# Query roots of all batches ahead of the loop, a value tile between two exponentials, a moved value copy and a folded rotary scale

### What does this kernel compute?

```python
x = x + _L0_xattn_ref(_layernorm(x, axis=-1), ctx_2048, _lenS2, ...)
x = x + _L0_attn_ref(...)
x = x + _L0_ffn_ref(...)
x = x + _L1_xattn_ref(_layernorm(x, axis=-1), ctx_2048, ..., pos_BxS2, itok_BxS_4096_4607)
x = x + _L1_attn_ref(...)
x = x + _L1_ffn_ref(...)
```

```python
q = (draft_hidden @ Wq.T).reshape(bsz, draft_len, H, HD)
q = _rms_norm(q, q_norm_w).transpose(0, 2, 1, 3)     # q / sqrt(mean(q*q) + 1e-6) * w
q = _rope(q, draft_position_ids)                      # q * cos + rotate_half(q) * sin
```

### Which lines change?

Four edits. (1) context_attention: the first of the two early value tiles is made one tile sooner, ahead of the weighing of the last but one key tile. (2) context_gqa: squares, sums and roots of the queries of all batches are made in the prologue. ACT squares the even heads and POOL the odd ones out of the stage; the PE sums each stage of four heads in four strips of 32 columns, after heads 6, 10 and 14 and after the first units; ACT takes four roots; SP stores them to DRAM and loads those of one batch, spread over all partitions, once ahead of the loop and once per turn. The loop loses its squares, sums and powers of queries. (3) In the loop, ACT's copy of value tile 4 comes ahead of the fourth key root. (4) rotary: gain and offset are applied while the turned heads are copied.

```diff
@@ context_attention, PE
-                        if j == len(KEYS) - 1:
-                            for first in range(VALUES_FIRST):
-                                values(b + 1, first, 1 - even)
+                        first = j - (len(KEYS) - VALUES_FIRST)
+                        if first >= 0:
+                            values(b + 1, first, 1 - even)
                         weigh(b, j)
@@ context_gqa, SP
+                def load_roots(b):
+                    sp.dma_start(rstd_q[:, :, :], q_roots[b].rearrange("(u k) -> u k", u=Q_UNITS).unsqueeze(0)
+                                 .broadcast_to([P, Q_UNITS, WIDE])).then_inc(q_root_loaded.sem, 16)
...
                     load_positions(positions)
+                    sp.wait_ge(q_rope_done.sem, q_rope_done.at(b, Q_UNITS))
+                    load_roots(b + 1)
                     spread_roots(b)
...
+                for k in range(STAGES):
+                    sp.wait_ge(q_root_done.sem, q_root_done.at(0, k + 1))
+                    sp.dma_start(q_roots[:, k * HEADS_PER_STAGE * SEQ:(k + 1) * HEADS_PER_STAGE * SEQ].rearrange("b (h k) -> h b k", k=SEQ),
+                                 rstd_q[0:P:STRIP, k % 2, :].rearrange("h (b k) -> h b k", b=BATCH)).then_inc(q_root_stored[k % 2].sem, 16)
+                for i in range(2):
+                    sp.wait_ge(q_root_stored[i].sem, q_root_stored[i].at(0, STAGES // 2))
+                load_roots(0)
                 queries_used(0)
@@ context_gqa, POOL
-                    g.wait_ge(q_root_done.sem, q_root_done.at(t, u + 1))
+                    g.wait_ge(q_root_loaded.sem, q_root_loaded.at(t))
                     g.tensor_tensor(q_sb[:, heads, :], q_next[:, heads, :], view(rstd_q[:, u, :]), ALU.mult).then_inc(q_rope_done.sem, 1)
 
+                for head in range(1, H, 2):
+                    g.wait_ge(odd_moved.sem, odd_moved.at(0, head // 2 + 1))
+                    if head >= 2 * HEADS_PER_STAGE:
+                        g.wait_ge(q_ss_done.sem, q_ss_done.at(0, head // HEADS_PER_STAGE - 1))
+                    else:
+                        g.wait_ge(xnT_done[1].sem, xnT_done[1].at(0))
+                    g.tensor_tensor(square_of_head(head).rearrange("p (b k) -> p b k", b=BATCH), stage_of(head), stage_of(head),
+                                    ALU.mult).then_inc(odd_squared.sem, 1)
@@ context_gqa, ACT
+                def query_power(k):
+                    a.wait_ge(q_ss_done.sem, q_ss_done.at(0, k + 1))
+                    if k >= 2:
+                        a.wait_ge(q_root_stored[k % 2].sem, q_root_stored[k % 2].at(0, k // 2))
+                    a.activation(rstd_q[:, k % 2, :], pv_ps[:, k % 2, :], ACT.Ln, scale=1.0 / D, bias=eps[:, 0:1]).then_inc(q_log_done.sem, 1)
+                    a.wait_ge(q_log_done.sem, q_log_done.at(0, k + 1))
+                    a.activation(rstd_q[:, k % 2, :], rstd_q[:, k % 2, :], ACT.Exp, scale=-0.5).then_inc(q_root_done.sem, 1)
...
                 for head in (0, 2, 4):
                     move_head(head)
+                    square_head(head)
...
+                move_head(10)
+                square_head(10)
+                query_power(0)
+                query_power(1)
+                for head in (12, 14):
                     move_head(head)
...
+                    square_head(head)
+                query_power(2)
+                query_power(3)
                 for u in range(AHEAD):
                     squares(0, u)
...
+                    copy_values(4)
                     power(3)
-                    copy_values(4)
                     low_copy(6)
...
-                        if j == 1:
-                            a.wait_ge(q_loaded.sem, q_loaded.at(b))
-                            a.wait_ge(ss_done.sem, ss_done.at(b, GROUPS))
-                            a.sem_inc(paused.sem, 1)
-                            for u in range(Q_UNITS):
-                                query_squares(b + 1, u)
-                        if j in (4, 7):
-                            query_power(b + 1, (4, 7).index(j))
@@ context_gqa, PE
+                def query_sums(k):
+                    if k >= 2:
+                        pe.wait_ge(q_log_done.sem, q_log_done.at(0, k - 1))
+                    last = (k + 1) * HEADS_PER_STAGE // 2
+                    pe.wait_ge(even_squared.sem, even_squared.at(0, last))
+                    pe.wait_ge(odd_squared.sem, odd_squared.at(0, last))
+                    for n in range(HEADS_PER_STAGE):
+                        mm = pe.matmul(pv_ps[STRIP * n:STRIP * n + STRIP, k % 2, :], K.ones[:, 0:STRIP],
+                                       square_of_head(k * HEADS_PER_STAGE + n), start=True, stop=True)
+                    mm.then_inc(q_ss_done.sem, 1)
...
+                    if head in (6, 10, 14):
+                        query_sums(head // HEADS_PER_STAGE - 1)
...
                 moved(H - 1)
-                for u in range(Q_UNITS):
-                    query_sums(0, u)
+                query_sums(STAGES - 1)
...
-                        if j == 2:
-                            pe.wait_ge(v_copied.sem, v_copied.at(b, len(KEYS)))
-                            query_sums(b + 1, 0)
-                        if j == 5:
-                            query_sums(b + 1, 1)
@@ rotary_and_gelu, DVE
-                    v.tensor_tensor(rot[:, :, :], rot[:, :, :], wide(head_rstd[:, :]), ALU.mult).then_inc(norm_steps.sem, 1)
-                    v.wait_ge(norm_steps.sem, norm_steps.at(t, 1))
-                    v.tensor_tensor(rot[:, :, :], rot[:, :, :], every(head_g[:, :]), ALU.mult).then_inc(norm_steps.sem, 1)
-                    v.wait_ge(norm_steps.sem, norm_steps.at(t, 2))
-                    v.tensor_tensor(rot[:, :, :], rot[:, :, :], every(head_b[:, :]), ALU.add).then_inc(normed_done.sem, 1)
+                    v.tensor_tensor(rot[:, :, :], rot[:, :, :], wide(head_rstd[:, :]), ALU.mult).then_inc(normed_done.sem, 1)
...
+                    v.tensor_scalar(kT[:, :, :], two(turn_ps[:, DIM:2 * DIM]), head_g[:, 0:1], head_b[:, 0:1],
+                                    ALU.mult, ALU.add).then_inc(qk_done.sem, 1)
+                    for m in range(4):
+                        last = v.tensor_scalar(q_head[:, m, :, :], two(turn_ps[:, 0:DIM]), place_g[:, m:m + 1], place_b[:, m:m + 1],
+                                               ALU.mult, ALU.add)
+                    last.then_inc(qk_done.sem, 1)
```

More of the change, by code:

```diff
@@ L1097, in context_gqa @@
         q_rows = nc.dram_tensor("gqa_q_rows", [BATCH, P, H * SEQ], F32, kind="Internal").ap()
+        head_squares = [rows_of[:, lo:lo + HEADS_PER_STAGE * WIDE].rearrange("p (h k) -> p h k", h=HEADS_PER_STAGE)
+                        for lo in (3 * ROWS, 0)]
+        q_roots = nc.dram_tensor("gqa_q_roots", [BATCH, H * SEQ], F32, kind="Internal").ap()
         tails = nc.dram_tensor("gqa_tails", [BATCH, P, CH, SEQ], F32, kind="Internal").ap()
@@ L1120, in context_gqa @@
         q_loaded = S.dma("q_loaded")
-        q_square_done = S.sig("q_square_done", per=Q_UNITS)
-        q_ss_done = S.sig("q_ss_done", per=Q_UNITS)
-        q_log_done = S.sig("q_log_done", per=Q_UNITS)
-        q_root_done = S.sig("q_root_done", per=Q_UNITS)
+        even_squared = S.sig("even_squared", per=H // 2)
+        odd_squared = S.sig("odd_squared", per=H // 2)
+        q_ss_done = S.sig("q_ss_done", per=STAGES)
+        q_log_done = S.sig("q_log_done", per=STAGES)
+        q_root_done = S.sig("q_root_done", per=STAGES)
+        q_root_stored = [S.dma(f"q_root_stored_{i}", per=STAGES // 2) for i in range(2)]
+        q_root_loaded = S.dma("q_root_loaded")
         q_by_cos_done = S.sig("q_by_cos_done", per=Q_UNITS)
@@ L1208, in stage_of, with square_of_head @@
             return stage[:, head // HEADS_PER_STAGE % 2, :, head % HEADS_PER_STAGE * SEQ:(head % HEADS_PER_STAGE + 1) * SEQ]
+        def square_of_head(head):
+            return head_squares[head // HEADS_PER_STAGE % 2][:, head % HEADS_PER_STAGE, :]
         def head_bank(head):
@@ L2496, in rotary_and_gelu @@
         gains = S.sb("gains", [P, 4, CH])
-        head_g = S.sb("head_g", [P, D])
-        head_b = S.sb("head_b", [P, D])
+        head_g = S.sb("head_g", [P, 1])
+        head_b = S.sb("head_b", [P, 1])
+        place_g = S.sb("place_g", [P, 4])
+        place_b = S.sb("place_b", [P, 4])
         cos = S.sb("cos", [P, D // 2])
@@ L2552, in rotary_and_gelu @@
         place_set = S.sig("place_set")
+        place_scaled = S.sig("place_scaled", per=2)
         prepare_chain = S.sig("prepare_chain", per=6)
         chain = S.sig("chain", per=7)
-        norm_steps = S.sig("norm_steps", per=2)
         ready2 = S.sig("ready2")
@@ L2889, in _ @@
                 wide = lambda ap: ap.unsqueeze(2).broadcast_to([P, G, D])
-                every = lambda ap: ap.unsqueeze(1).broadcast_to([P, G, D])
                 N.statistics(v, 0)
@@ L2897, in _ @@
                 v.wait_ge(heads_loaded.sem, heads_loaded.at(0, 6))
```

(7 more changed lines are left out.)

40 lines of the change are left out of this document (14 added, 26 removed).

### What did one profiled run look like?

How to read it: one execution, slowest core, us unless ns; L and a number is a source line. 1 busy time by engine, 2 the same in 40 slices (tenths; PEclk the granted TensorE clock), 3 DMA queues, 4 the chain that set the end, 5 groups by cost and what they waited for, 6 DMA issues and landing times. The chain is left out here.

```text
span 1934.6 us, 36419 instructions
## 1 busy us (share of the span) xinstructions
PE 1686.3 (87%) x13588; PEld 1104.7 (57%) x13588; DVE 1266.6 (65%) x2477; ACT 907.1 (47%) x1509; POOL 564.3 (29%) x564
## 2 busy tenths in 40 slices
PE   5788888888966887878999999999999999999477
PEld 3455555555543566433765748476584856758354
DVE  6475376457525676458677686877768677776684
ACT  6456545635633343235536264553636345363223
POOL 6034033313403333007133151512416051241110
PEclk9999999999987997989999999999999999999678
DMA  4764684486364001342112021211202121110200
GB/s 144 174 159 127 134 208 124 111 187 156 102 157 144 9 13 42 128 147 100 47 56 71 31 71 46 88 50 39 88 13 89 46 74 53 38 53 0 74 24 22
DMA packets 100888, 166.39 MB, mean 86 GB/s; under 512 B 16521, under 2 KB 91175, under 8 KB 100010
## 3 DMA queue, kind: packets, MB, share of 16 engines
q1 hardware_dynamic: 67402, 112.07, 17.8%
q10 hardware_dynamic: 33376, 52.79, 12.6%
HBM read 137.07 MB, written 27.77 MB: 85 GB/s over the span
## 5 line engine op out<-in xcount | busy, mean ns | idle before, releaser
L1855 DVE TENSOR_TENSOR gqa_work<-gqa_big_ps,gqa_work 128x512 f32<-128x512 f32 x208 | 140.8, 690 | 121.0 <-PE gqa_big_ps L1647 103.8
L1546 PE MATMUL gqa_big_ps<-gqa_weights_ctxT,gated_weights_wqk 128*128 128x416 f32 (+1 forms) x524 | 201.2, 522 | 4.5 <-DVE gqa_by_sin L1803 4.5
L1667 PEld LDWEIGHTS gqa_pv_ps<-gqa_v,gqa_work 128*128 128x128 f32 x1664 | 199.7, 191 | 7.4 <-ACT gqa_work L1510 3.3
L1667 PE MATMUL gqa_pv_ps<-gqa_v,gqa_work 128*128 128x129 f32 x1664 | 202.2, 275 | 0.0
L1647 PE MATMUL gqa_big_ps<-gqa_q,gqa_k 128*128 128x256 f32 x832 | 198.0, 381 | 1.2 <-DVE gqa_peaks L1831 1.2
L1510 ACT ACTIVATE gqa_work<-gqa_work 128x1024 f32<-128x1024 f32 x104 | 109.9, 1057 | 174.0 <-DVE gqa_work L1855 174.0
L1605 PE MATMUL gqa_pv_ps<-gated_weights_wv,gqa_weights_ctxT 128*128 128x512 f32 x384 | 181.7, 596 | 10.9 <-ACT gqa_v L1440 10.9
L1803 DVE SCALAR_TENSOR_TENSOR gqa_by_sin<-gqa_big_ps,gqa_norm_w,gqa_sin 64x416 f32<-64x416 f32 (+1 forms) x260 | 169.1, 650 | 6.2 <-POOL gqa_k L1338 0.2
L1338 POOL TENSOR_TENSOR gqa_k<-gqa_k,gqa_by_sin 128x416 f32<-128x416 f32 (+1 forms) x128 | 127.4, 995 | 152.5 <-DVE gqa_by_sin L1803 149.6
L1647 PEld LDWEIGHTS gqa_big_ps<-gqa_q,gqa_k 128*128 128x128 f32 x832 | 151.9, 190 | 31.3 <-issue 11.5
L1831 DVE TENSOR_REDUCE gqa_peaks<-gqa_big_ps 128x1 f32<-128x416 f32 (+1 forms) x256 | 133.0, 583 | 37.8 <-PE gqa_big_ps L1627 37.8
(11 more groups left out here) (441 smaller groups left out, 3187.4 us busy)
## 6 DMA issues: line engine op xcount, KB each, us to landing
cross_k_stack<-cross_k_spread ACTq DMA_DIRECT2D x32, 672.0 KB, 14.2
gqa_work<-gqa_rstd_rows SPq DMA_DIRECT2D x24, 832.0 KB, 4.9
cross_k_stack<-cross_k_spread ACTq DMA_DIRECT2D x32, 528.8 KB, 10.1
gqa_weights_ctxT<-in_ctxT SPq DMA_DIRECT2D x7, 1601.0 KB, 6.5
cross_k_spread<-cross_k_parts SPq DMA_DIRECT2D x24, 448.0 KB, 6.2
cross_k_spread<-cross_k_parts SPq DMA_DIRECT2D x24, 352.5 KB, 2.9
gqa_pos<-in_pos SPq DMA_DIRECT2D x10, 800.5 KB, 4.2
gqa_work<-gqa_rstd_rows SPq DMA_DIRECT2D x8, 834.0 KB, 4.1
```

The lines of the kernel that those rows point to most:

```text
L1546: mm = pe.matmul(big_ps[:, u % 3, 0:hi - lo], wk[:, m, g * D:(g + 1) * D], ctxT[:, m, lo:hi], start=(m == 0), stop=(m == CH - 1))
L1667: mm = pe.matmul(pv_ps[:, i // 3, i % 3 * 129:i % 3 * 129 + 129], prob[0:n, j % SLOTS, i, :], v_sb[0:n, PLACE[j], i // 2, :], start=(j == ...
L1855: v.tensor_tensor(prob[0:n, j % SLOTS, 4 * half:4 * half + 4, :].rearrange("p i k -> p (i k)"), big_ps[0:n, 2 * (j % 2) + half, :], peak_r ...
```

### How fast was the old version?

| | us |
|---|---|
| median of 3 runs | 1936.25 (1934.89 to 1939.79) |
| the profiled execution | 1936.37 |
| its span, first to last instruction | 1934.6 |
| PE busy | 1686.3 (87%) |
| DVE busy | 1266.6 (65%) |
| ACT busy | 907.1 (47%) |
| POOL busy | 564.3 (29%) |
| mean granted TensorE clock | 0.948 |

### What was predicted before the run?

The PE, busy in 87% of the span and nearly unbroken in the grouped-query stage, was taken as the bound. Terms -13.8 + 4.5 + 0 + 0 - 0.7 = -10.0 us took 1936.4 to 1926.4 us, range 1919 to 1932.

### Did it help?

About level: a run takes 0.47% less time than it did.

The changed kernel takes 1924.9 us (median of 12 runs) beside 1934.9 us for the kernel before in the same comparison (12 runs): ratio 0.9953, 95% interval 0.9937 to 0.9968, so 9.1 us less by the ratio and 10.0 by the medians. On another occasion, beside the kernels of the last experiments, the same pair gave 0.9936 (0.9914 to 0.9958). The forecast was 1926.4 us, 10.0 less.

A forecast was written before the change was run, and what follows sets the result against it.

The forecast's parts named there:

- Roots in the loop: context_gqa loop: two sums of query squares per turn leave the PE's unbroken line, 16 x 0.86 = 13.8 us less.
- rival d: Loop: the freed time becomes a wait for DVE or ACT, so the kernel is slower at 1940.2 us; chance 0.03.
- The sums between heads: Ahead of the loop: three sets of sums between heads cost the PE 3 x 1.05 = 3.1 us.
- POOL's squares against DVE: Ahead of the loop: POOL's last square collides with DVE's angle steps after head 15, +1.1 us, bounds 0 to 1.3.
- rival (b): Longer prologue: POOL's squares meet DVE three more times, 3 x 1.27 = 3.8 us, giving 1930.2; chance 0.08.
- First head to fourth unit: Ahead of the loop: the stretch from the first head to the PE's fourth unit grows by 4.2 us.
- The roots' way through DRAM: Ahead of the loop: storing and reloading roots ties with the PE at its sixth unit, +0.3 us.
- The rivals of late stores or of a slow load: Prologue: root stores land 6 us later, 1932.4, chance 0.08; or the load takes 19.1 us, 1942.0, chance 0.03.
- The value copy: Loop: moving ACT's fifth value copy gives 0, since POOL's multiply releases the second key cast; bound -3.7 us.
- The value tile: context_attention: the earlier value tile gives 0, because the trial's fifth product awaits DVE's first maximum; bound -6.8 us.
- rival (a): context_attention: the moved value tile pays too, 6.8 us less, giving 1919.6; chance 0.07.
- The folded scale: Rotary: two DVE products fewer per tile against dearer copies (+0.35), in sum -0.7 us, bounds -4.7 and +1.

The follow-up runs named there:

- one_value_tile: The kernel before with only the value tile moved in context_attention; ratio 0.9993 (0.9976 to 1.0010).
- whole_again: The whole changed kernel run once more, unchanged, against the kernel before on another occasion; ratio 0.9936 (0.9914 to 0.9958).
- one_roots: The kernel before with only the query roots moved ahead of the loop in context_gqa; ratio 0.9936 (0.9923 to 0.9948).
- rotary_split: The kernel before with only the folded rotary scale, its copies rearranged: DVE scales queries once into SBUF, ACT makes two of four places; ratio 0.9982 (0.9964 to 1.0000).

### Why was the prediction right, and the step that was not?

- **Roots in the loop**: right in place and size. 16 x 0.86 = 13.8 us was forecast, and 1.72 came off each of turns 2 to 8, with no idle entry and no new wait (rival d), in every trace with the roots moved (112.13 to 112.16 a turn). The first turn gained less: from the fourth unit to the first addition it is 116.35 us before and 115.08 after, so 1.27 (see the way through DRAM below). The load of roots in SP's queue costs nothing that the turn shows.
- **The sums between heads**: right place, size off. A set of sums was put at 1.05 us and measures 1.18, so 3.6 instead of 3.1.
- **POOL's squares against DVE**: 1.1 was forecast from one collision, in an angle step. What came were four: each of the four copies of a finished group of heads (DVE's L1800) starts 0.02 or 0.03 us behind a square of POOL and takes 1.16 or 1.17 us instead of 0.29. So the three more collisions of rival (b) came, but not their price. Behind each of the first three copies DVE soon has idle time again, in which it waits for the next head, behind the first for 0.54 and then for 3.94 us before the second copy comes (rows in the last section), and that takes up the 0.87; only the fourth copy stands in DVE's stretch without idle time and passes its 0.87 on. What the prediction said against rival (b), that DVE is idle between heads, held. Of the other squares three began behind an angle step of DVE and were themselves late.
- **First head to fourth unit**: 4.2 forecast, 4.46 at one clock (one_value_tile 40.84, whole_again 45.30). The 5.3 between the first two traces holds 0.9 us of a clock that stayed low longer while the first heads ran: seven heads took 15.24 us in after and 13.89 in whole_again.
- **The roots' way through DRAM**: forecast as a tie at the sixth unit, worth 0.3. The tie is there: in after the third sine half ends at 882.09 and the sixth unit starts at 882.72, with no wait. The rivals of late stores or of a slow load are out: POOL waits 2.56 us for the load in after, and the load lands 4.3 us after its issue. But it isn't free. DVE waits 2.76 us for POOL at its third sine half, where it was idle for 1.97 before, and catches up only in part. It is then late at its last sine half, and the first trial product of the first turn waits for that, in both kernels 0.33 us behind its end. Before and after:

```profile
909.51 0.69 PE L1627 MATMUL gqa_big_ps<-gqa_k_low,gqa_q_low 128*128 128x417 bf16 x3 [0.41 <-DVE gqa_by_sin L1803]
```

```profile
909.05 0.69 PE L1665 MATMUL gqa_big_ps<-gqa_k_low,gqa_q_low 128*128 128x417 bf16 x3 [0.87 <-ACT gqa_rstd_strips L1487]
```

Counted from the fourth unit the product starts 0.44 us later (33.71 and 33.27), and the first turn gained 0.45 less than the others: so the cost is about 0.45 where 0.3 was put, in another place. In whole_again and one_roots this wait is 0.45 and 0.40, but there the PE itself is later: from the fourth to the fifth unit it takes 6.1 and 6.2 us against 5.05 in after (5.13 before), as the value tile between the two takes 3.3 to 3.4 us instead of 2.3, at a granted clock of 0.63 and 0.68 over the 9 us around it against 0.77. Whether the longer hole on the PE ahead of it (7.2 us, 4.5 before) causes the lower clock stays open: after has the same hole and a clock of 0.77.
- **The value copy**: right. 0 was forecast because POOL's multiply, not ACT, releases the second cast; alone it gives 0.9994, and the freed time is a wait for POOL.
- **The value tile**: right, though the first comparison spoke for rival (a). 0 was forecast because DVE's first maximum releases the fifth product. The run alone, the wait that moved, and the tile made twice all show it.
- **The folded scale**: this step was wrong, in sign. "I take 0.35, between the two" put an operation at 0.34 to 0.41 us by the key copy's price, and it costs 0.45, so the copies cost 0.80 more, not 0.35. Most of it is the query copy, 1.14 to the next start before and four times 0.45 now; the key copy went from 0.33 to 0.45. At one clock tile 0 gives 0.65 back (11.86 us from biased projections to scores, 11.21 in whole_again) instead of 1.05, and the others lose 0.4 each (from 11.2 not folded to 11.6 folded) instead of 0.35, 0, 0: -0.65 + 3 x 0.4 = +0.6 us, and 1.0005 is what the run alone says. The bound of +1 held it. The 3.7 us between the first two traces is mostly not the fold: in that stage the same 820 products keep the PE busy for 89.9 us before and 92.4 after, which makes 2.5 of it, and rotary_and_gelu from the last turn of the loop to the end takes 143.6 to 148.7 us over all traces, with 143.6 and 148.5 both where the scale is not folded.

With the terms as measured the sum is -13.8 + 4.46 + 0.45 + 0.6 = -8.3 us, where the forecast had -10.0. Three small terms were off in the same direction, by 0.26, 0.15 and 1.3 us too little cost. The measured 9.1 us (6.2 to 12.2) and 12.4 us on the other occasion hold both sums, so that the medians of the first comparison give the forecast's 10.0 to the tenth is luck.

### What carries over to other kernels?

Work that an engine without idle time does in its line comes off the time one for one, and moving it ahead of a loop costs once, here 4.9 us against 1.7 saved in each turn: read the longest gapless stretch first. Before crediting a filled wait, look at the next wait of the same engine and at what releases it; if that is another engine with no idle time ahead of it, the gain becomes a wait there, and making the added work twice is a cheap test of it. And compare two profiled executions in a stage that neither version touches before believing a difference of a few microseconds in another: here the same code differed by 3.0 us, and only parts run alone could tell.

### What did the runs show of the hardware?

**POOL and DVE on SBUF.** Who starts first decides who is late. In after, four squares of POOL start 0.02 or 0.03 us ahead of a copy of DVE, and the copies take 1.16 or 1.17 us instead of 0.29. Three others start behind one of DVE's angle steps (the one shown by 0.16 us), which keeps its length, and the squares take 1.81 to 2.62 us instead of 1.04. POOL and DVE in after:

```profile
839.60 1.04 POOL L1357 TENSOR_TENSOR gqa_k<-gqa_work 128x512 f32<-128x512 f32 x1 [0.81 <-DVE gqa_work L1794]
...
859.58 2.62 POOL L1357 TENSOR_TENSOR gqa_k<-gqa_work 128x512 f32<-128x512 f32 x1 [2.83 <-DVE gqa_work L1794]
863.78 1.04 POOL L1357 TENSOR_TENSOR gqa_k<-gqa_work 128x512 f32<-128x512 f32 x1 [1.58 <-DVE gqa_work L1794]
...
839.63 1.16 DVE L1800 COPY gqa_q_raw<-gqa_work 128x256 f32<-128x256 f32 x1
...
842.26 0.69 DVE L1794 COPY gqa_work<-gqa_big_ps 128x512 f32<-128x512 f32 x1 [0.54 <-PE gqa_big_ps L1608]
846.89 0.69 DVE L1794 COPY gqa_work<-gqa_big_ps 128x512 f32<-128x512 f32 x1 [3.94 <-PE gqa_big_ps L1608]
...
859.42 1.88 DVE L1757 SCALAR_TENSOR_TENSOR gqa_angle<-gqa_turns,gqa_angle 128x1665 f32<-128x1665 f32 x1
...
863.80 1.16 DVE L1800 COPY gqa_q_raw<-gqa_work 128x256 f32<-128x256 f32 x1
```

The Trainium skill (SBUF — State Buffer, Who interferes with whom) says that the one that issues first holds the shared ports for its whole instruction and the other blocks. The trace agrees to about 0.15 us: the copy at 863.80 ends at 864.96, the square that began ahead of it at 864.82. A price for each square on DVE, which the prediction worked with, leaves out that DVE can be the first, and that idle time of DVE behind the collision takes the rest.

**A scaled and shifted copy costs more than a copy.** On 256 fp32 elements from PSUM, DVE's copy has a duration of 0.41 us and its scale-and-shift by two columns 0.54; from SBUF by one column it has 0.35 (rotary_split). The broadcast product made 1024 elements in 1.23, which four scale-and-shifts of 256 took 1.89 for. Two things lie in that difference: the scale-and-shift is the dearer operation, and each operation has a part that doesn't grow with its size. DVE's copies and products of 256, 512 and 1024 fp32 elements take 0.42, 0.69 and 1.23 us in the trace of before, which makes, as an estimate, 0.27 for every 256 elements and about 0.15 for each operation.
